# Field-pair products in quads: part sums folded by accumulating transfers within SBUF, inside pairs regrouped, kernel weights in a ring of slots

## The chip, the cores and the metric

One core of one Trainium2 chip. The metric is the device time of one execution in microseconds (us); lower is better. What this kernel's measurement can tell from no change is about 0.2%.

## What is computed

32 embedding rows of 64 numbers are looked up for each of 512 samples. For each of the 496 pairs of fields (i, j) the bilinear form of the two rows with its own 64x64 matrix gives one number; these 496 numbers and 16 dense features go through a perceptron of 512, 256 and 1 units, all in float32:

```
e = stack([tbl_f[ids[:, f]] for f in range(32)], axis=1)      # [512, 32, 64]
z = einsum('bpe,fpe,bpf->bp', e[:, row_idx], kernel, e[:, col_idx])   # 496 pairs
h = relu(concat([z, dense_ctx]) @ W_top1 + b_top1)
h = relu(h @ W_top2 + b_top2)
y = h @ W_top3
```

## The kernel before, in words

The fields are taken in 16 **stages** J of two fields each, 128 rows of the transposed `factor[:, J, :]`. Stages 0 to 2 (small tables) are made by one-hot matmuls (L566, 20.7 us at the start); the other 13 are looked up by 8 indirect transfers each, issued by GpSimd in the order of the stages (L453), then **turned** by four TensorE transposes (L577) and copied to SBUF by ScalarE (L475).

A **block** (m, J) is the work for stage m against stage J. There are 128 of three kinds:

- 88 **pair blocks** (L604, L605): two matmuls of 64 rows by 128 columns that run side by side make u for the four field pairs in a PSUM buffer of `u_ps` (three buffers, NU); VectorE multiplies it by `factor[:, m]` into a slot of `prod` (L540).
- 8 **single blocks** (L601, L602): the pairs inside two stages, by two matmuls of 64 by 64.
- 32 **batch blocks** (L598): the same four pairs with the batch on the partitions; VectorE multiplies (L523), and ScalarE sums over the entries with 16 accumulating activations a block (L483). They need no matmul for the sum.

The other 96 blocks form 46 **rounds** of four strips (two pair blocks, or one and two singles). The entries of a round are summed over the partitions by four matmuls of 128 rows by 32 columns with the 0/1 matrix `sel_sb` into rows of a bank of `z_ps` (L626, a **sum**); a full bank is copied by VectorE (L516). Three banks are made so, the fourth by ScalarE.

`plan` writes out the order of TensorE and VectorE (`steps`) and of ScalarE (`act_steps`) from costs written in the file; the engines then work through their lists in that order and wait on semaphores. SyncE loads the matrices of the blocks in 12 chunks, chunk c once block `edges[c - 2]` is done (L418), then the perceptron's weights (L432 to L436) and the dense rows (L439). At the end TensorE does the first layer (L406, L632), the second (L638, L642) and the third (L647).

Of the kernel before, what the change touches and what calls it, by code (L numbers as in the profile page):

```python
# [16 lines left out]
TS = 4  # L17
XG = 5
NQ = 2
XP = 4  # L20
# [5 lines left out]
DENSE_ROUNDS = 14  # L26
# [3 lines left out]
CHUNKS_AHEAD = 2  # L30


LOOKUP_US, LANDS_US, FIRST_LOOKUP_US = 5.0, 3.5, 9.5
FIRST_HOT_US, HOT_STAGE_US = 8.2, 6.9
TURN_US, COPY_US = 0.6, 0.8
BLOCK_US, SUM_US, SWITCH_US, PRODUCT_US = 0.86, 0.86, 0.17, 1.15
FIRST_WARM, HALF_WARM = 20, 12
REDUCE_US, BANK_US = 3.85, 0.7
BURST_BLOCKS = 4

# [3 lines left out]
FIRST_QUAD = 3  # L44
BATCH_UNITS = {J: (3, 5) if 9 <= J < 15 else (3,) for J in range(6, NJ)}
UNITS_A_BANK = 16
# [6 lines left out]
def dma_stages():  # L53
    return [J for J in range(NJ) if not is_hot(J)]

# [15 lines left out]

def blocks():

    out = []
    for J in range(NJ):
        if J % 4 == 3:
            out += [(J - 3, J - 3), (J - 1, J - 1)]
        units = BATCH_UNITS.get(J, ())  # L80
        others = [m for m in range(J) if m not in units and m - 1 not in units]
        for u, q in enumerate(units):
            first, end = (2 * (len(others) * v // (2 * len(units))) for v in (u, u + 1))
            out += [(q, J), (q + 1, J)] + [(m, J) for m in others[first:end]]
        out += [(m, J) for m in (others[end:] if units else others)]
    return out


def single(block):
    return block[0] == block[1]  # L90


def quad_of(block):

    m, J = block
    q = m - (m - FIRST_QUAD) % 2
    return (q - FIRST_QUAD) // 2 if not single(block) and q in BATCH_UNITS.get(J, ()) else None


def batch_units():  # L100

    return [n for n, b in enumerate(blocks()) if quad_of(b) is not None and (b[0] - FIRST_QUAD) % 2 == 0]


def block_width(block):
    return E if single(block) else P


def strips_of(block):

    m, J = block
    if single(block):
        return [((2 * m, 2 * m + 1), (2 * m + 2, 2 * m + 3))]
    return [((2 * m, j), (2 * m + 1, j)) for j in (2 * J, 2 * J + 1)]


def rounds():


    out, strip = [], STRIPS  # L120
    for n, block in enumerate(blocks()):
        if quad_of(block) is not None:
            continue
        if strip == STRIPS:
            out.append([])
            strip = 0
        out[-1].append((n, strip))
        strip += len(strips_of(block))
        assert strip <= STRIPS
    return out  # L130


def bank_of(g):

    return (0, g) if g < DENSE_ROUNDS else (1 + (g - DENSE_ROUNDS) // 16, (g - DENSE_ROUNDS) % 16)


def last_of_bank(g):
    return g + 1 == len(rounds()) or bank_of(g + 1)[0] != bank_of(g)[0]
# [7 lines left out]
def z_rows():  # L147

    order = field_order()
    row = np.full((NBANK, P), -1, np.int64)  # L150
    for g, parts in enumerate(rounds()):
        k, r = bank_of(g)
        for n, first in parts:
            for s, halves in enumerate(strips_of(blocks()[n])):
                for h, (i, j) in enumerate(halves):
                    row[k, 32 * (first + s) + 2 * r + h] = pair_index(*sorted((order[i], order[j])))
    for u, n in enumerate(batch_units()):
        m, J = blocks()[n]
        for h in range(2):
            for i in range(4):  # L160
                row[NBANK - 1, batch_row(u, h, i)] = pair_index(*sorted((order[2 * m + i], order[2 * J + h])))
    for c in range(STRIPS):
        for i in range(4):
            row[0, 32 * c + 2 * DENSE_ROUNDS + i] = F * (F - 1) // 2 + 4 * c + i
    assert len(batch_units()) == UNITS_A_BANK and bank_of(len(rounds()) - 1) == (NBANK - 2, 15)
    assert sorted(row.ravel()) == list(range(NBANK * P))
    return row


def chunk_edges():  # L170

    edges = [0]
    for size in CHUNK_BLOCKS:
        edges.append(edges[-1] + size)
    while edges[-1] < len(blocks()):
        edges.append(min(edges[-1] + BLOCKS_A_CHUNK, len(blocks())))
    return edges


def columns():  # L180

    return [0] + list(np.cumsum([block_width(b) for b in blocks()]))


def needs(block):

    return block[1] + 1 if single(block) else block[1]


def plan():  # L190
# [4 lines left out]
    landed = {J: FIRST_LOOKUP_US + 2 * LOOKUP_US * (d + 1) + LANDS_US for d, J in enumerate(dma_stages())}  # L195
    landed |= {J: FIRST_HOT_US for J in HOT_STAGES}
    cost = {J: HOT_STAGE_US if is_hot(J) else TURN_US for J in range(NJ)}
    all_rounds, block = rounds(), blocks()
    ends = {parts[-1][0]: g for g, parts in enumerate(all_rounds)}

    steps = [("warm", FIRST_WARM)]
    pe = dve = act = FIRST_HOT_US
    turned, product, act_steps, queue, reduced = {}, {}, [], [], []
    todo, pending, fresh, burst = list(range(NJ)), [], [], 0

    def reduce(until, count):

        nonlocal act
        while queue and (max(act, queue[0]) < until or len(reduced) < count):
            act = max(act, queue.pop(0)) + REDUCE_US  # L210
            act_steps.append(("reduce", len(reduced)))
            reduced.append(act)

    def turn():
        nonlocal pe, act
        J = todo.pop(0)
        steps.append(("turn", J))
        pe = max(pe, landed[J]) + cost[J]
        reduce(pe, len(reduced) + len(queue) - XP)
        act_steps.append(("turn", J))  # L220
        act = turned[J] = max(act, pe) + COPY_US

    def add_sum():
        nonlocal pe, dve
        g = pending.pop(0)
        steps.append(("sum", g))
        pe = max(pe, product[all_rounds[g][-1][0]]) + SUM_US
        if last_of_bank(g):
            steps.append(("bank", bank_of(g)[0]))
            dve = max(dve, pe) + BANK_US  # L230

    for J in HOT_STAGES:
        turn()
    for n in range(len(block)):
        while needs(block[n]) not in turned:
            while len(pending) > 1 and max(pe, product[all_rounds[pending[0]][-1][0]]) + SUM_US <= landed[todo[0]]:
                add_sum()
            turn()
            if needs(block[n]) in turned and pending and product[all_rounds[pending[0]][-1][0]] <= pe:
                add_sum()  # L240
        steps.append(("block", n))
        pe = max(pe, turned[needs(block[n])], product.get(n - NU, 0)) + BLOCK_US
        batch = quad_of(block[n]) is not None
        free = 0
        if batch and len(reduced) + len(queue) >= XP:
            reduce(0, len(reduced) + len(queue) - XP + 1)
            free = reduced[len(reduced) + len(queue) - XP]
        dve = max(dve, pe, free) + PRODUCT_US
        product[n] = dve + 0.2
        if batch:  # L250
            queue.append(product[n])
        burst += 1
        if n in ends:
            fresh.append(ends[n])
        if burst >= BURST_BLOCKS and n + 1 < len(block):
            while todo and landed[todo[0]] <= pe:
                turn()
            pe += SWITCH_US
            while pending:
                add_sum()  # L260
# [446 lines left out]
```

## Time and profile before

| what | value |
|---|---|
| median of 3 runs | 232.1 us (231.85 to 232.16) |
| profiled execution | 231.93 us |
| its span in the trace | 230.0 us (1.93 us lie outside it) |
| PE busy | 220.8 us, 96% |
| DVE busy | 171.8 us, 75% |
| ACT busy | 137.4 us, 60% |
| POOL busy | 101.2 us, 44% |

The profile is of one execution. A matmul of float32 shows as two records, and records of matmuls that run side by side overlap, so the busy time of PE is not the time at its best rate. PE's granted clock is full in every slice.

### The profile page before, as it was taken

How to read it: one execution, taken by the hardware profiler on the slowest of the kernel's cores; microseconds unless marked ns; L12 is line 12 of the kernel's file. 1: busy time of each engine (PE TensorE's matmuls, PEld its weight loads, DVE VectorE, ACT ScalarE, POOL GpSimd, SP SyncE). 2: the span in 40 equal slices, each digit the busy share in tenths (PEclk: the TensorE clock that was granted, in tenths of full speed). 3: DMA queues.
4: the chain of work that ended last, by engine and by line, in shares of the span. 5: the costliest groups of instructions: out<-in, count | busy, mean ns of one | idle time of the engine just before them, and what ended most of it. 6: DMA issues, size and time to landing. Idle time of an engine off the chain costs nothing.

```text
span 230.0 us, 4178 instructions
## 1 busy us (share of the span) xinstructions
PE 220.8 (96%) x1244; PEld 89.7 (39%) x1244; DVE 171.8 (75%) x188; ACT 137.4 (60%) x1049; POOL 101.2 (44%) x108
## 2 busy tenths in 40 slices
PE   7999989899979699999999999998999999999995
PEld 2333333234243335544254444542453333333441
DVE  0899778874959589799899879889988989830100
ACT  0031021101948595999999989999999997010222
POOL 4788777777777777777777740000000000000000
PEclk9999999999999999999999999999999999999999
DMA  6795124421141151151231510300910000000000
GB/s 178 211 297 217 23 51 138 122 70 23 35 154 26 29 157 27 31 161 31 51 139 30 162 25 0 128 1 0 342 34 0 1 3 0 0 3 0 0 0 0
DMA packets 8201, 16.68 MB, mean 73 GB/s; under 512 B 2930, under 2 KB 3318, under 8 KB 8052
## 3 DMA queue, kind: packets, MB, share of 16 engines
q1 hardware_dynamic: 3496, 11.38, 14.9%
q0 software_dynamic: 3328, 3.41, 7.6%
q10 hardware_dynamic: 1356, 1.64, 2.6%
q8 instruction: 10, 0.16, 0.3%
q14 instruction: 11, 0.09, 0.1%
HBM read 16.42 MB, written 0.00 MB: 71 GB/s over the span
## 4 chain that ended last, share of the span: by engine, by line
PE 82%; ACT 13%; DVE 2%; issue 2%; DVEq 0%
PE u_ps L604 27%; PE z_ps L626 16%; ACT early L483 12%; PE u_ps L598 10%; PE u_ps L566 9%; PE u_ps L601 3%; PE u_ps L406 3%; PE t_ps L551 3%; PE t_ps L577 3%; PE u_ps L638 2%; PE t_ps L406 1%; PE u_ps L632 1%; ACT factor L475 1%; PE u_ps L642 1%; PE u_ps L605 1%
## 5 line engine op out<-in xcount | busy, mean ns | idle before, releaser
L483 ACT ACTIVATE early<-early 128x64 f32<-128x64 f32 x512 | 122.3, 246 | 11.6 <-DVE early L523 11.6
L540 DVE TENSOR_TENSOR prod<-u_ps,factor 128x1024 f32<-128x1024 f32 x88 | 102.7, 1217 | 13.3 <-PE u_ps L605 12.9
L483 ACT ACTIVATION_READ_ACCUMULATOR early<-early 128x1 f32 x512 | 98.4, 192 | 0.0
L604 PE MATMUL u_ps<-factor,k_sb 64*128 64x512 f32 x176 | 84.5, 604 | 1.3 <-issue 0.7
L605 PE MATMUL u_ps<-factor,k_sb 64*128 64x512 f32 x176 | 84.7, 605 | 0.0
L453 POOL DMA_INDIRECT gathered<-in_tbl,ids_sb x72 | 67.9, 943 | 21.9 <-issue 21.9
L604 PEld LDWEIGHTS u_ps<-factor,k_sb 64*128 64x128 f32 x176 | 30.1, 186 | 45.5 <-issue 42.5
L626 PE MATMUL z_ps<-prod,sel_sb 128*32 128x512 f32 x368 | 46.5, 601 | 0.0
L523 DVE TENSOR_TENSOR early<-u_ps,quads 128x1024 f32<-128x1024 f32 x32 | 38.0, 1219 | 8.6 <-PE u_ps L598 7.7
L453 POOL DMA_INDIRECT quads<-in_tbl,ids_sb x32 | 33.1, 1035 | 12.0 <-issue 9.4
L598 PE MATMUL u_ps<-k_sb,factor 64*128 64x256 f32 x256 | 31.5, 384 | 2.0 <-ACT factor L475 2.0
L598 PEld LDWEIGHTS u_ps<-k_sb,factor 64*128 64x128 f32 x256 | 23.9, 187 | 15.1 <-issue 8.4
L605 PEld LDWEIGHTS u_ps<-factor,k_sb 64*128 64x128 f32 x176 | 29.6, 186 | 0.0
L510 DVE TENSOR_SCALAR h_sb<-early,hot_rows 128x512 f32<-128x512 int32 x48 | 20.2, 491 | 5.8 <-DMA early<-in_hot_ids 5.8
L475 ACT COPY factor<-t_ps 128x512 f32<-128x512 f32 x13 | 7.4, 569 | 23.8 <-PE t_ps L577 23.8
L566 PE MATMUL u_ps<-h_sb,early 125*64 125x512 f32 x96 | 20.8, 593 | 0.0
L626 PEld LDWEIGHTS z_ps<-prod,sel_sb 128*32 128x32 f32 x368 | 8.5, 108 | 26.5 <-DVE prod L540 10.0
L566 PEld LDWEIGHTS u_ps<-h_sb,early 125*64 125x64 f32 x96 | 6.8, 136 | 13.5 <-issue 6.8
L475 ACT COPY factor<-u_ps 128x512 f32<-128x512 f32 x3 | 1.8, 586 | 13.9 <-PE u_ps L566 13.9
L516 DVE COPY z_sb<-z_ps 128x512 f32<-128x512 f32 x3 | 2.0, 683 | 10.2 <-PE z_ps L626 10.2
L601 PE MATMUL u_ps<-factor,k_sb 64*64 64x512 f32 x16 | 8.5, 611 | 1.2 <-issue 1.2
L491 ACT ACTIVATE h_sb<-t_ps,b_sb 128x512 f32<-128x512 f32 x1 | 0.7, 687 | 14.7 <-PE t_ps L632 14.7
(37 smaller groups left out, 85.1 us busy)
## 6 DMA issues: line engine op xcount, KB each, us to landing
k_sb<-in_kern SPq DMA_DIRECT2D x4, 768.0 KB, 4.3
k_sb<-in_kern SPq DMA_DIRECT2D x4, 736.0 KB, 4.3
early<-in_hot_ids SPq DMA_DIRECT2D x6, 256.0 KB, 5.0
early<-in_tbl ACTq DMA_DIRECT2D x6, 224.0 KB
gathered<-in_tbl,ids_sb POOLq DMA_INDIRECT x72, 2.5
w_sb<-in_w SPq DMA_DIRECT2D x1, 1024.0 KB, 5.9
k_sb<-in_kern SPq DMA_DIRECT2D x1, 704.0 KB, 3.9
quads<-in_tbl,ids_sb POOLq DMA_INDIRECT x32
```

The source lines that it names most:

```text
L453: pool.indirect_dma_start(lookup_sb(J, t)[:, h * E:(h + 1) * E], None, tables[f], bass.IndirectOffsetOnAxis(ap=ids_sb[:, t, f:f + 1], axis=0),
L475: act.copy(factor[:, n, :], turn_ps(n)).then_inc(x_ready, 1)
L483: last = act.activation(one, one, ACT.Copy, accum_out=batch_z[:, 2 * (n % 2) + t, z:z + 1])
L510: dve.tensor_scalar(hot[:, pair % RING, h, :], hot_ids[:, 2 * i + h, :], hot_rows[:, c:c + 1], None, ALU.is_equal).then_inc(hot_ready, 1)
L523: dve.tensor_tensor(batch_prod[:, w % XP, :, :], u_ps[n % NU][:, :, :], by.rearrange("p q t c -> p q (t c)").to_broadcast([P, 2, B]), ALU. ...
L540: dve.tensor_tensor(prod[:, g % TS, s:s + 2, :], u[:, :, :], factor[:, m:m + 1, :].to_broadcast([P, 2, B]), ALU.mult).then_inc(prod_ready, 1)
L566: last = pe.matmul(to[h * E:(h + 1) * E, :], t_raw[:, 2 * i + h, c, :], hot[0:HOT_ROWS, pair % RING, h, :], start=c == 0, stop=c == HOT_CH ...
L598: last = pe.matmul(u[:, h, 4 * E * t:4 * E * (t + 1)], factor[rows, J, b:b + P], k[rows, :], start=True, stop=True)
L601: pe.matmul(u[0:E, 0, :], k[E:P, :], factor[E:P, m, :], start=True, stop=True)
L604: pe.matmul(u[:, 0, :], k[0:E, :], factor[0:E, J, :], start=True, stop=True)
L605: last = pe.matmul(u[:, 1, :], k[E:P, :], factor[E:P, J, :], start=True, stop=True)
L626: last = pe.matmul(z_ps[32 * c:32 * c + 32, :], sel_sb[:, 30 - 2 * r:62 - 2 * r], prod[:, n % TS, c, :], start=r == 0, stop=last_of_bank(n))
```

## The change

- **Quads and folds.** Stages are joined in quads (four fields). From stage 9 on, a quad against stage J that is not a batch block makes two **fold** blocks: the lower 32 entries of all eight pairs, then the upper 32, each a product with `split`, a rearranged copy of the quad's factors. Four fold blocks fill two slots of `prod`; GpSimd then issues a transfer within SBUF that adds the second slot to the first (`accum_op`, 128 rows of 2048 numbers), and one sum takes the place of two. 56 fold blocks make 14 such folds.
- **Inside pairs.** The 8 single blocks go. 8 **next** blocks hold, beside stage m against the first field of J, a pair inside m and one cross pair; 4 **rest** blocks hold the inside and cross pairs that remain, with `swapped`, a copy of two factors with the halves exchanged. Blocks: 24 pair, 8 next, 4 rest, 56 fold, 32 batch, 124 in all. Rounds and their sums: 32 instead of 46.
- **Copies within SBUF.** SyncE makes `split` (8 transfers for each of 6 quads) and `swapped` (2 for each rest block) between its loads.
- **Ring of chunks.** The block matrices lie in 5 slots of 12 blocks instead of all at once; `prod` has 7 slots instead of 4; the one-hot buffers and the tables of the start lie in `prod`; the batch ring has 5 slots, the lookup ring 4.
- **Order.** Half of the first layer (`early`) stands ahead of the last four sums; the reductions of ScalarE are ordered by quarters of a block; batch blocks start at stage 5.

```diff
-DENSE_ROUNDS = 14
+SLOTS = 7
+QUADS = [(0, 1), (3, 4), (2, 5)] + [(J, J + 1) for J in range(6, NJ, 2)]
+ROW_QUADS = [(3, 4), (6, 7)]
+BATCH_FROM = {(3, 4): 5, (6, 7): 11}
+FOLD_FROM = 9
+RESTS = {b[1]: (a, b) for a, b in zip(QUADS[::2], QUADS[1::2])}
+FOLD_QUADS = [q for q in QUADS if q not in ROW_QUADS and q != QUADS[-1]] + [(6, 7)]
...
+    steps += [("early", k) for k in range(NBANK - 2)]
...
+            def swap_fields(i):
+
+                a, b = RESTS[block[rests[i]].J][0]
+                sp.wait_ge(x_ready, rank[b] + 1)
+                if i:
+                    sp.wait_ge(u_ready, rests[i - 1] + 1)
+                sp.dma_start(swapped[0:E, :], factor[E:P, b, :]).then_inc(swapped_in, 16)
+                sp.dma_start(swapped[E:P, :], factor[0:E, a, :]).then_inc(swapped_in, 16)
+
+            def split_quad(i):
+
+                a, b = FOLD_QUADS[i]
+                sp.wait_ge(x_ready, rank[b] + 1)
+                for half in range(2):
+                    for j in range(4):
+                        first = j % 2 * E + half * E // 2
+                        sp.dma_start(split[32 * j:32 * j + 32, i, half, :],
+                                     factor[first:first + E // 2, (a, b)[j // 2], :]).then_inc(split_in[i], 16)
...
+            for c in range(EARLY_CHUNKS, chunks + CHUNKS_AHEAD):
+                while moves and moves[0][0] < edges[c - CHUNKS_AHEAD]:
+                    _, what, i = moves.pop(0)
+                    if what == "rest":
+                        swap_fields(i)
+                    else:
+                        split_quad(i)
+                if c < chunks:
+                    sp.wait_ge(u_ready, edges[c - CHUNKS_AHEAD])
+                    load_chunk(c)
+            assert not moves
             sp.dma_start(w1_sb[:, :, :], w1).then_inc(weights_in, 16)
...
+                elif what == "fold":
+                    r = all_rounds[n]
+                    pool.wait_ge(prod_ready, r.blocks[-1] + 1)
+                    pool.dma_start(prod[:, r.slot % SLOTS, :, :], prod[:, r.other % SLOTS, :, :],
+                                   accum_op=ALU.add).then_inc(folded[n], 16)
...
+                    elif kind == "rest":
+                        pe.wait_ge(swapped_in, 2 * 16 * (rests.index(n) + 1))
+                        a, b = RESTS[J][1]
+                        pe.matmul(u[0:E, 0, :], k[0:E, 0:E], swapped[0:E, :], start=True, stop=True)
+                        pe.matmul(u[E:P, 0, :], k[E:P, E:P], swapped[E:P, :], start=True, stop=True)
+                        pe.matmul(u[0:E, 1, :], k[E:P, 0:E], factor[E:P, b, :], start=True, stop=True)
+                        last = pe.matmul(u[E:P, 1, :], k[0:E, E:P], factor[0:E, a, :], start=True, stop=True)
+                    elif kind == "next":
+                        pe.matmul(u[:, 0, :], k[0:E, :], factor[0:E, J, :], start=True, stop=True)
+                        pe.matmul(u[0:E, 1, :], k[E:P, 0:E], factor[E:P, m, :], start=True, stop=True)
+                        last = pe.matmul(u[E:P, 1, :], k[E:P, E:P], factor[E:P, J, :], start=True, stop=True)
...
+                elif what == "early":
+                    if n == 0:
+                        pe.wait_ge(weights_in, 5 * 16)
+                        pe.wait_ge(dense_in, STRIPS * 16)
+                    pe.wait_ge(z_ready, n + 1)
...
+                    r = all_rounds[n]
+                    first = n == 0 or last_of_bank(n - 1)
+                    if r.folded:
+                        pe.wait_ge(folded[n], 16)
+                    else:
+                        pe.wait_ge(prod_ready, r.blocks[-1] + 1)
```

What moves in the order of the engines, at three places. First TensorE where the hot stages end and the blocks begin, before the change (L604 and L605 are a pair block, L601 and L602 a single block, L577 the transposes of a turn):

```order
L604 MATMUL u_ps<-factor,k_sb 128x512
L605 MATMUL u_ps<-factor,k_sb 128x512
L601 MATMUL u_ps<-factor,k_sb 64x512
L602 MATMUL u_ps<-factor,k_sb 64x512
L577 MATMUL t_ps<-ident,quads 128x128 x8
```

And after it (L814 to L816 are a next block, L818 and L819 a pair block, L784 a turn):

```order
L814 MATMUL u_ps<-factor,k_sb 128x512
L815 MATMUL u_ps<-factor,k_sb 64x512
L816 MATMUL u_ps<-factor,k_sb 64x512
L818 MATMUL u_ps<-factor,k_sb 128x512
L819 MATMUL u_ps<-factor,k_sb 128x512
L818 MATMUL u_ps<-factor,k_sb 128x512
L819 MATMUL u_ps<-factor,k_sb 128x512
L784 MATMUL t_ps<-ident,quads 128x128 x4
```

A next block has three matmuls of two shapes where a pair or a single block has two of one shape.

Second, the end of SyncE's queue, before:

```order
L418 DMA k_sb<-in_kern 128x1408 [waits u_ready]
L418 DMA k_sb<-in_kern 128x1024 [waits u_ready]
L432 DMA w_sb<-in_w 128x2048
L433 DMA w_sb<-in_w 128x1024
L434 DMA w_sb<-in_w 128x2
```

and after (L583 is the load of a chunk, L591 and L592 the swap for the last rest block, L628 on the weights):

```order
L583 DMA k_sb<-in_kern 128x1536 [waits u_ready]
L583 DMA k_sb<-in_kern 128x768 [waits u_ready]
L591 DMA swapped<-factor 64x512 [waits u_ready,x_ready]
L592 DMA swapped<-factor 64x512
L628 DMA w1_sb<-in_w1 128x2048
L629 DMA w2_sb<-in_w2 128x1024
```

The weights now stand behind a swap that waits until block 120 of 0 to 123 is done on TensorE.

Third, the end of TensorE's queue, before (L611 the transposes of the batch bank, L626 sums, L406 and L632 the first layer):

```order
L611 MATMUL t_ps<-ident,batch_z 128x128 x4
L626 MATMUL z_ps<-prod,sel_sb 32x512 x12
L406 MATMUL t_ps<-z_sb,w_sb 128x512 x3
L406 MATMUL u_ps<-z_sb,w_sb 128x512 x6
L626 MATMUL z_ps<-prod,sel_sb 32x512 x4
```

and after (L571 the first layer, L848 sums, L834 the transposes):

```order
L812 MATMUL u_ps<-factor,k_sb 64x512
L571 MATMUL u_ps<-z_sb,w_sb 128x512 x8
L848 MATMUL z_ps<-prod,sel_sb 32x512 x12
L834 MATMUL t_ps<-ident,batch_z 128x128 x4
L848 MATMUL z_ps<-prod,sel_sb 32x512 x4
L571 MATMUL u_ps<-z_sb,w_sb 128x512 x8
```

Eight matmuls of the first layer moved ahead of the last four sums, and with them the wait for the weights and the dense rows.

## Rows read from the trace of the kernel before

**Rows 1.** The page: busy time of each engine, share of the span, instructions.
```profile
PE 220.8 (96%) x1244; PEld 89.7 (39%) x1244; DVE 171.8 (75%) x188; ACT 137.4 (60%) x1049; POOL 101.2 (44%) x108
```

**Rows 2.** The chain that ended last, by line, share of the span.
```profile
PE u_ps L604 27%; PE z_ps L626 16%; ACT early L483 12%; PE u_ps L598 10%; PE u_ps L566 9%; PE u_ps L601 3%; PE u_ps L406 3%; PE t_ps L551 3%; PE t_ps L577 3%; PE u_ps L638 2%; PE t_ps L406 1%; PE u_ps L632 1%; ACT factor L475 1%; PE u_ps L642 1%; PE u_ps L605 1%
```

**Rows 3.** Stretches: PE, PEld, DVE, ACT, POOL busy (instructions), clock, DMA share, GB/s.
```profile
70.00:80.00 10.00, 8.01 (x54) 3.84 (x48) 7.33 (x7) 7.95 (x64) 7.56 (x9) 1.00 0.15 29
180.00:190.00 10.00, 10.00 (x64) 3.80 (x62) 9.19 (x11) 10.00 (x86) 0.00 (x0) 1.00 0.01 2
```

**Rows 4.** The chain in order of time: start us, us, what.
```profile
28.78 0.62 PE u_ps L604
...
45.34 0.72 issue
...
69.73 7.75 ACT early L483 x64
...
136.41 11.46 ACT early L483 x96
```

**Rows 5.** Groups by line and shape: count, busy us, mean ns, idle before.
```profile
L540 DVE TENSOR_TENSOR prod<-u_ps,factor 128x1024 f32<-128x1024 f32 x88 | 102.7, 1217 | 13.3 <-PE u_ps L605 12.9 <-issue 0.3
...
L604 PE MATMUL u_ps<-factor,k_sb 64*128 64x512 f32 x176 | 84.5, 604 | 1.3 <-issue 0.7 <-DVE prod L540 0.6
...
L626 PE MATMUL z_ps<-prod,sel_sb 128*32 128x512 f32 x368 | 46.5, 601 | 0.0
```

**Rows 6.** PE in order of time: start us, us, line, operation, tile, shape, records.
```profile
111.13 0.59 PE L605 MATMUL u_ps<-factor,k_sb 64*128 64x512 f32 x1
...
111.56 0.59 PE L605 MATMUL u_ps<-factor,k_sb 64*128 64x512 f32 x1
...
112.09 0.64 PE L602 MATMUL u_ps<-factor,k_sb 64*64 64x512 f32 x1
...
113.09 1.07 PE L626 MATMUL z_ps<-prod,sel_sb 128*32 128x512 f32 x8
...
114.09 0.64 PE L602 MATMUL u_ps<-factor,k_sb 64*64 64x512 f32 x1
```

**Rows 7.** The end of the chain in order of time.
```profile
201.15 0.59 PE t_ps L611 x4
201.73 2.71 PE z_ps L626 x24
...
207.22 5.15 PE u_ps L406 x12
212.37 1.00 PE z_ps L626 x8
...
219.57 5.15 PE u_ps L638 x12
```

**Rows 8.** VectorE in order of time, a stretch without waits.
```profile
188.50 9.25 DVE L540 TENSOR_TENSOR prod<-u_ps,factor 128x1024 f32<-128x1024 f32 x8 [0.72 <-PE u_ps L605]
```

**Rows 9.** GB/s in 40 slices of 155:205; then transfers: KB each, us to landing.
```profile
GB/s 0 0 0 0 0 167 410 419 397 324 10 0 0 0 0 0 0 0 0 0 7 0 0 0 0 13 0 0 0 0 0 0 0 0 0 0 0 0 13 0
...
w_sb<-in_w SPq DMA_DIRECT2D x1, 1024.0 KB, 5.9
...
ids_sb<-in_ids SPq DMA_DIRECT2D x1, 64.0 KB, 2.0
...
b_sb<-in_b SPq DMA_DIRECT2D x1, 1.0 KB, 5.8
```

**Rows 10.** GpSimd in order of time: the 32nd and the last lookup.
```profile
44.65 0.94 POOL L453 DMA_INDIRECT quads<-in_tbl,ids_sb  x1 [0.31 <-issue]
...
134.51 0.94 POOL L453 DMA_INDIRECT gathered<-in_tbl,ids_sb  x1 [0.30 <-issue]
```

**Rows 11.** SyncE's queue in order of time: first and last weights, dense rows.
```profile
160.73 0.43 SPq L432 DMA_DIRECT2D w_sb<-in_w  x1
...
162.93 0.45 SPq L436 DMA_DIRECT2D b_sb<-in_b  x1
163.43 1.44 SPq L439 DMA_DIRECT2D z_sb<-in_dense  x4
```

More of the change, by code:

```diff
@@ L1 @@
+from collections import namedtuple
 from contextlib import ExitStack
@@ L16 @@
 STRIPS = 4
[L17 to L20, printed above, removed]
+SLOTS = 7
+XG = 4
+XP = 5
 NU = 3
@@ L69, in pair_index, with quad_of @@
     return i * (2 * F - i - 1) // 2 + j - i - 1
+def quad_of(m):
+    return next(q for q in QUADS if m in q)
 def blocks():
-    out = []
+    out, late, early = [], [], 0
     for J in range(NJ):
[L78 to L85, printed above, removed]
@@ L86, in blocks @@
-    return out
[L89 to L97, printed above, removed]
+        units, groups, single = [], [], []
+        for q in QUADS:
+            if q[1] < J:
+                whole = J < FOLD_FROM or (q, J) in WHOLE
+                kind = "batch" if BATCH_FROM.get(q, NJ) <= J else "pairs" if whole else "fold"
+                if kind == "pairs":
+                    single += [[Block(kind, m, J)] for m in q]
+                else:
+                    (units if kind == "batch" else groups).append([Block(kind, q[0], J, half) for half in range(2)])
+            elif q[0] < J:
+                single.append([Block("next" if q[1] == J else "pairs", q[0], J)])
@@ new lines, in blocks @@
+        if J in RESTS:
+            single.append([Block("rest", J, J)])
+        if J >= FOLD_FROM:
+            late += single
+            count = (early + len(late)) // 4 * 4 - early
+            single, late = late[:count], late[count:]
+        early += len(single)
+        others = groups + single
+        for u, unit in enumerate(units):
+            first, end = (len(others) * v // len(units) for v in (u, u + 1))
+            out += unit + sum(others[first:end], [])
+        out += sum([] if units else others, [])
@@ L100, in batch_units @@
+    return out
 def batch_units():
-    return [n for n, b in enumerate(blocks()) if quad_of(b) is not None and (b[0] - FIRST_QUAD) % 2 == 0]
-def block_width(block):
-    return E if single(block) else P
+    return [n for n, b in enumerate(blocks()) if b.kind == "batch" and b.half == 0]
 def strips_of(block):
[L111 to L114, printed above, removed]
+    _, m, J, _ = block
@@ L170, in chunk_edges @@
 def chunk_edges():
-    edges = [0]
-    for size in CHUNK_BLOCKS:
-        edges.append(edges[-1] + size)
+    edges, sizes, second = [0], list(CHUNK_BLOCKS), [n + 1 for n in batch_units()]
     while edges[-1] < len(blocks()):
-        edges.append(min(edges[-1] + BLOCKS_A_CHUNK, len(blocks())))
-    return edges
[L180 to L187, printed above, removed]
+        end = min(edges[-1] + (sizes.pop(0) if sizes else BLOCKS_A_CHUNK), len(blocks()))
+        edges.append(end - (end in second))
@@ L202, in plan @@
+    round_at = {n: g for g, r in enumerate(all_rounds) for n in r.blocks}
+    steps, act_steps, pool_steps = [("warm", FIRST_WARM)], [], []
     pe = dve = act = FIRST_HOT_US
-    turned, product, act_steps, queue, reduced = {}, {}, [], [], []
-    todo, pending, fresh, burst = list(range(NJ)), [], [], 0
[L206 to L212, printed above, removed]
+    pool = FIRST_LOOKUP_US
@@ L241, in plan @@
-        steps.append(("block", n))
[L242 to L247, printed above, removed]
-        dve = max(dve, pe, free) + PRODUCT_US
-        product[n] = dve + 0.2
-        if batch:
-            queue.append(product[n])
+            if block[n].J in turned:
+                add_sums(max(0, len(pending) - 1))
@@ L276, in build @@
     ALU, ACT = mybir.AluOpType, mybir.ActivationFunctionType
-    block, at = blocks(), columns()
+    block = blocks()
     edges = chunk_edges()
```

490 lines of the change are left out of this document (318 added, 172 removed).

## Prediction

> **What bounds the kernel now.** I read the busy shares first: PE 96%, the next engine 75% [rows 1]. The chain agrees: blocks, sums and batch blocks of PE fill it, and the reductions of ScalarE hold 12% [rows 2]. The stretches show two kinds of stage. In most, as 180:190, PE is busy throughout and DVE has 0.8 us of 10 to spare; in 70:80 PE lacks 2 us [rows 3]. There a turn's copy stood behind reductions in ScalarE's list: 7.75 us of them are on the chain, and 11.46 us later [rows 4]. So the kernel is PE's count of work plus some waits, with DVE close behind. What counts is how much PE work goes, and where DVE becomes the limit.
>
> **Unit prices.** Records of a matmul lie 0.43 us apart (111.13 to 111.56), two a block, so a block is 0.86 us of PE, whatever the mean of 604 ns says [rows 5, 6]. A sum, from 113.09 to the next block at 114.09, takes 1.00, of which 0.86 is its own, and the changes of shape around it cost about 0.09 before and 0.25 behind; I take 0.34 for a group of sums [rows 6]. A turn is 0.59 us, as the transposes at 201.15, and after it a block that needs the stage waits for ScalarE's copy, 0.72 us on the chain [rows 4, 7]. On DVE a product reads 1217 ns, but eight in a row take 9.25 us: 7 steps and one whole, so 1.147 us a block [rows 5, 8].
>
> As a test on the kernel before: from the first block at 28.8 [rows 4], 128 blocks (109.7), 42 sums (36.0), 32 groups (10.9), 13 turns (7.7) and the shapes of the single blocks (1) end at 194.1; the trace has 201.15 [rows 7]. 7 us were waits, those on ScalarE's order among them.
>
> **What goes.** 14 sums and 4 blocks less, 15.4 us of PE, and some 5 to 9 groups of sums, 2 to 3 us. Most of the waits on ScalarE should go too: a reduction is now cut in quarters, and the copies stand early in its list (that of stage 13, turned after block 75, waits for the reductions up to a quarter of block 69). But DVE needs 124 x 1.147 = 142 us, so PE's gain can't all be kept.
>
> **What is added.**
> - *Next blocks.* Their three matmuls are of two shapes. Bounds: nothing, if the 64x128 matmul runs beside the two 64x64 ones, as L604 runs beside L605; or a second 0.86 us and two changes of shape, 1.2 us in all. In the rows a matmul of another shape starts only when the earlier shape is through (111.56 to 112.09 is 0.53, not 0.43; single block to sum and back likewise) [rows 6]. I take 1.2 us, 8 times. The page TensorEngine Tiling (Array Packing) of the Trainium skill, section Key Properties, says that a change of the tiling mode drains TensorE; by it this block costs what I take, without it the sum would end some 7 us earlier, and the gaps of 0.1 us in the rows agree, though none shows two shapes at once. A rest block is four 64x64 matmuls in four corners: 0.86 us and 0.2 for the shapes; at the other end, were its corners taken in pairs, another 0.86, four times.
> - *Folds.* No row has an adding transfer. Its size is 1 MB. Lower bound of the time it holds the transfer engines: 1 MB at the 419 GB/s that the weights reach, 2.5 us. Upper bound: two whole transfers of 1 MB (5.9 us to landing) less the 2.0 us that 64 KB take, 7.8 us [rows 9]. I take 5 us, twice the lower end, as both operands are read, and 2 us to land. The page Collectives: The Full Stack of the Trainium skill, section on the bandwidth ceiling, says an add halves the rate because it needs two source reads; no run here shows it yet. GpSimd issues a fold in about the time of a lookup, 1.25 us with its gap [rows 10]. A fold's sum stands 8 to 12 blocks (9 to 14 us) behind its last product, so 1.3 + 7 us hide; if that cover goes, PE waits and DVE after it.
> - *Lookups behind folds.* Stage 6 is issued at 45.6 and a stage takes 10 us, up to 135.5 [rows 10]. Now 9 of the 14 folds stand among the lookups and wait for products. Stage 15 is then issued by about 151 and needed near 157: hidden. Stages 6 to 10 land 2.5 us after issue, within a microsecond or two of PE's arrival: no wait, but no gain either if PE were faster there.
> - *Swaps and splits.* 56 transfers of SyncE, each about 0.45 us to issue [rows 11], 64 or 128 KB, most of them 10 or more blocks ahead of their use. Free, but for one: the last swap waits for block 120, and the weights queue behind it.
> - *ScalarE* has the same 32 reductions at 3.83 us (11.46 for three) [rows 4], 123 us, and starts two units sooner; it ends with room before the batch transposes.
>
> **The sum.**
> 1. Blocks 0 to 55, to the end of turn 11: PE sets it. 56 blocks 48.0, 16 sums 13.7, 12 groups 4.1, 9 turns 5.3, 4 next 4.8, 2 rest 0.4, one copy wait 0.7: 77.0 us from 28.8, so 105.8.
> 2. Blocks 56 to 75: 0.8 for the copy of stage 11; 20 blocks 17.1, 2 next 2.4, 5 sums 4.3, 4 groups 1.4, 2 turns 1.2. PE needs 26.4, DVE 22.9. 133.0.
> 3. Blocks 76 to 119: PE needs 47.3, DVE 44 x 1.147 plus 0.6 for the bank: 51.1. DVE sets it. First product at 134.1, last ends at 185.3.
> 4. The end. Block 119 is on PE at 181.9 to 182.7, a sum to 183.7, block 120 to 184.8. Then two swaps are issued (0.95) and the weights: from the first issue at 160.73 to the landing of the last (issued at 162.93, 5.8 us) is 8.0 us before [rows 9, 11]. They land at 193.9; I add 1.0 for the last fold, issued at the same time (bounds 0 and 2.5). PE is through with block 123 at 190.0 and waits 4.9 us.
> 5. From 194.9: 8 matmuls of the first layer 6.9, three sums 2.7, transposes 0.6, a sum 1.0, 8 more 6.9; from the second layer on 230.0 - 219.6 = 10.4 [rows 7]. 28.5 us: 223.4. The work of this tail is that of before (201.15 to 230.0 is 28.85), in another order.
>
> With the 1.93 us outside the span: **225.3 us**, against the profiled execution's 231.93; the median of before, 232.1, is 0.2 above that execution. I say 225.
>
> **Rivals.**
> - *Next blocks overlap.* 4 x 1.2 fall in part 1 and 2 x 1.2 in part 2, both PE's; part 4 hangs on the weights. 225.3 - 7.2 = 218. For it: tiles that share no rows do run together [rows 6]. Against: the gaps at each change of shape. Chance 0.2.
> - *The folds become the bound (slower).* The first fold is due at about 92, 14 of them follow each other on one queue, and behind the last come 1.2 to issue, 2 to land, two sums 1.9, and 18.9 us of transposes, sum, half the first layer and the rest, 1.9 outside: 118 + 14X for X us of engine time each. It meets 232 at X = 8.2. At the upper row bound of 7.8 the time is 227; at 10 it is 258. So it is slower only if an add costs more than two whole transfers. For it: nothing in the trace bounds the add itself, and chunks and lookups share the engines. Chance 0.1.
> - *The weights cost nothing.* If they land in under 5 us, part 4 loses its wait: 220.4. Against it: the same five transfers took 8 us alone. Chance 0.1.
> - *Waits stay.* The kernel before lost 7 us to waits beyond its count of work. If the buffers between PE and DVE, now nearly equal, lose 5 us, it is 230. For it: in part 3 PE has only 4 us to spare. Chance 0.12, a fifth of it at or above 232.
>
> That the change doesn't do what it says (folds issued so late that each sum waits) is the second rival in another form.
>
> **How the numbers follow.** The forecast has 0.48. A measurement can tell 0.2%, 0.5 us, from no change. Faster: the forecast, the first and third rivals and most of the fourth, 0.87; same 0.03; slower 0.10, nearly all the folds. The range: at the low end overlap of the next blocks and no contention, 217.5; at the high end folds at their upper bound together with waits, 231.
>
> **What would show it.** Right: sums 32 in the profile and PE's busy time down by some 10 us or more; DVE back to back from about 134 to 185; a next block of about 2 us; the weights issued after block 120 and an idle stretch of PE of 4 to 5 us before the first layer. Wrong: next blocks of 0.86; PE idle before sums with a transfer on `prod` as the releaser; folds that hold the engines for over 8 us; ScalarE on the chain ahead of a turn.

## The result, and the profile after

The changed kernel takes **241.3 us** (median of 4 runs, 240.87 to 241.68), the kernel before 232.1: ratio 1.037 [1.032, 1.042]. It is slower; the forecast was 225.0, faster. The profiled execution took 241.18 us, its span is 239.4. Executions of the kernel before fall in two groups, near 232.1 and 233.9 us, and ratios to it carry that scatter; of e1, e5, e8 and e11 one execution in four was over 1.5% above the fastest, and the medians given count it while the ratios leave it out. All sums below are made against that span and the forecast's span of 223.4: **16.0 us** are to be explained.

The page of the changed kernel: busy time of each engine, TensorE's granted clock and the transfer engines in 40 slices of 6 us, and the two queues that carry most ([rows 1] answer to the first line).

```profile
PE 219.4 (92%) x1148; PEld 88.5 (37%) x1148; DVE 165.4 (69%) x176; ACT 138.4 (58%) x1049; POOL 115.5 (48%) x122
...
PEclk9999999999999999999999999999999995579999
DMA  5894117231474641899999698989867999300000
...
q0 software_dynamic: 5344, 18.10, 37.1%
q1 hardware_dynamic: 6440, 15.58, 20.7%
```

TensorE and VectorE are a little less busy than before. New are the transfer engines, mostly full from 96 to 204 us, and a clock of 0.5 of full speed, 1.2 GHz of 2.4, in two slices near the end. What TensorE waited for, by releaser: us in total, times, longest.

```profile
PE u_ps L809 <- DMA swapped<-factor: 5.3, 1, 5.3
PE u_ps L571 <- DMA b_sb<-in_b: 4.7, 1, 4.7
PE t_ps L784 <- DMA gathered<-in_tbl,ids_sb: 1.9, 3, 1.0
PE z_ps L848 <- DMA prod<-prod: 1.7, 2, 1.2
```

Four kinds of transfer, none of which stood in this list before. The transfers' own list has KB each and median us from issue to landing; w1 took 5.9 before [rows 9].

```profile
prod<-prod POOLq DMA_DIRECT2D x14, 1024.0 KB, 9.2
k_sb<-in_kern SPq DMA_DIRECT2D x8, 768.0 KB, 7.5
...
w_sb<-in_w SPq DMA_DIRECT2D x1, 1024.0 KB, 10.8
```

The end, in the chain in order of time (start us, us, what; SPq is the issue of a transfer). [rows 7] show the end before.

```profile
192.64 0.50 SPq L591
...
194.11 0.59 SPq L628
...
197.76 1.83 SPq L631
...
199.64 8.16 DMA b_sb<-in_b
...
208.59 8.96 PE u_ps L571 x16
217.56 2.71 PE z_ps L848 x24
...
221.85 7.06 PE u_ps L571 x16
228.91 5.15 PE u_ps L861 x12
```

The last swap is issued at 192.64, 7.8 us later than forecast; the last weight lands at 207.8; and the first eight matmuls of the first layer take 8.96 us where eight more of the same shape take 7.06 a little later. Stretches of the same time (length, busy PE, PEld, DVE, ACT, POOL, then granted clock, share of the transfer engines, GB/s) show why:

```profile
196.00:200.00 4.00, 0.63 (x4) 0.00 (x0) 1.22 (x1) 1.00 (x9) 0.00 (x0) 0.84 1.06 180
200.00:204.00 4.00, 1.99 (x8) 0.33 (x8) 0.07 (x1) 0.00 (x0) 0.00 (x0) 0.50 0.87 298
204.00:208.00 4.00, 0.00 (x0) 0.00 (x0) 1.16 (x1) 0.00 (x0) 0.00 (x0) 0.50 0.37 123
208.00:212.00 4.00, 3.40 (x4) 1.50 (x5) 0.00 (x0) 0.00 (x0) 0.00 (x0) 0.50 0.01 4
212.00:216.00 4.00, 4.00 (x10) 1.81 (x9) 0.00 (x0) 0.00 (x0) 0.00 (x0) 0.96 0.00 0
```

TensorE had little to do from 196 on, the clock went to its lower level, and it stayed there into the first layer.

**Theories.** A: the traffic of the folds; they fill the transfer engines, and everything else that moves lands late. B: GpSimd's order; lookups stand behind folds that wait for products. C: the end of SyncE's queue; the weights stand behind a swap that waits for block 120. D and E come in with later runs. Ratios are to the kernel before, timed on the same chip. The runs e1 to e4, e5 to e8, e9 to e11 and e12 were on four chips, so differences across these groups are given by the ratios too.

### The profile page after: what moved, and what is told of

It is laid out like the page before. It is cut to its first block, busy times and chain, and to the rows that moved or that the text cites. A ratio compares the mean times of both kernels' runs of the same rounds, so it can differ in the third digit from the quotient of the medians.

```text
span 239.4 us, 4038 instructions
## 1 busy us (share of the span) xinstructions
PE 219.4 (92%) x1148; PEld 88.5 (37%) x1148; DVE 165.4 (69%) x176; ACT 138.4 (58%) x1049; POOL 115.5 (48%) x122
## 3 DMA queue, kind: packets, MB, share of 16 engines
q0 software_dynamic: 5344, 18.10, 37.1%
## 4 chain that ended last, share of the span: by engine, by line
PE 62%; DMA 16%; POOL 7%; issue 7%; DVE 4%; SPq 3%; ACT 1%; DVEq 0%
PE u_ps L818 19%; PE z_ps L848 10%; PE u_ps L773 9%; PE u_ps L571 7%; PE u_ps L804 7%; DMA gathered<-in_tbl,ids_sb 7%; POOL gathered L650 5%; DMA prod<-prod 4%; DMA b_sb<-in_b 3%; DVE prod L749 3%; PE t_ps L784 2%; PE u_ps L861 2%; DMA early<-in_hot_ids 2%; PE u_ps L814 2%; POOL prod L657 2%
## 5 line engine op out<-in xcount | busy, mean ns | idle before, releaser
L818 PE MATMUL u_ps<-factor,k_sb 64*128 64x512 f32 x160 | 79.9, 612 | 0.9 <-ACT factor L677 0.7
L819 PE MATMUL u_ps<-factor,k_sb 64*128 64x512 f32 x160 | 80.6, 616 | 0.0
L749 DVE TENSOR_TENSOR prod<-u_ps,split 128x1024 f32<-128x1024 f32 x56 | 65.0, 1216 | 7.6 <-PE u_ps L819 7.6
L749 DVE TENSOR_TENSOR prod<-u_ps,factor 128x1024 f32<-128x1024 f32 x36 | 42.4, 1218 | 19.4 <-PE u_ps L816 9.1
L818 PEld LDWEIGHTS u_ps<-factor,k_sb 64*128 64x128 f32 x160 | 26.4, 185 | 45.4 <-issue 42.5
L657 POOL DMA_DIRECT2D prod<-prod x14 | 13.1, 937 | 44.2 <-DVE prod L749 44.0
L848 PE MATMUL z_ps<-prod,sel_sb 128*32 128x512 f32 x256 | 32.6, 602 | 1.7 <-DMA prod<-prod 1.7
L819 PEld LDWEIGHTS u_ps<-factor,k_sb 64*128 64x128 f32 x160 | 26.1, 185 | 0.0
L714 DVE TENSOR_SCALAR prod<-early,hot_rows 128x512 f32<-128x512 int32 x48 | 20.1, 489 | 5.9 <-DMA early<-in_hot_ids 5.8
L773 PE MATMUL u_ps<-prod 125*64 125x512 f32 x96 | 20.8, 593 | 0.8 <-DVE prod L714 0.8
L571 PE MATMUL u_ps<-z_sb,w_sb 128*128 128x512 f32 x32 | 16.1, 661 | 4.7 <-DMA b_sb<-in_b 4.7
L773 PEld LDWEIGHTS u_ps<-prod 125*64 125x64 f32 x96 | 8.0, 136 | 13.3 <-issue 7.6
```

What stands on the lines that cost most here:

```text
L571: return pe.matmul(h1_ps(m), w1_sb[:, k, m * P:(m + 1) * P], z_sb[:, k, :], start=k == 0, stop=k == NBANK - 2)
L657: pool.dma_start(prod[:, r.slot % SLOTS, :, :], prod[:, r.other % SLOTS, :, :], accum_op=ALU.add).then_inc(folded[n], 16)
L714: dve.tensor_scalar(hot[:, pair % RING, h, :], hot_ids[:, 2 * i + h, :], hot_rows[:, c:c + 1], None, ALU.is_equal).then_inc(hot_ready, 1)
L749: dve.tensor_tensor(to, u_ps[n % NU][:, :, :], by, ALU.mult).then_inc(prod_ready, 1)
L773: last = pe.matmul(to[h * E:(h + 1) * E, :], t_raw[:, 2 * i + h, c, :], hot[0:HOT_ROWS, pair % RING, h, :], start=c == 0, stop=c == HOT_CH ...
L818: pe.matmul(u[:, 0, :], k[0:E, :], factor[0:E, J, :], start=True, stop=True)
```

## The experiments

**e1_weights_first.** The weights and the dense rows move in SyncE's list from behind the last swap to behind the last chunk, which is issued near 159 us.

```diff
+                if c == chunks:
+                    sp.dma_start(w1_sb[:, :, :], w1).then_inc(weights_in, 16)
...
-            sp.dma_start(w1_sb[:, :, :], w1).then_inc(weights_in, 16)
```

> Changed kernel with one move: the weights and dense rows are issued after the last chunk, ahead of the last swap (about 160 us instead of 194). Theory A (the transfer engines are full from 95 us on; folds, lookups and weights all land late) expects the 1.5 MB only to be moved into the full stretch, delaying folds there: 236 to 240 us. Theory B (GpSimd's order: a fold waiting for its products holds the lookups behind it) expects the loss before block 119 unchanged and the tail shorter, as C. Theory C (the tail is lost to the queue: weights behind a swap that waits for block 120) expects the first layer to start right behind block 123, which now waits only for a swap without weights beside it (198 to 200 us): 229 to 232 us.

Measured: 237.4 us, 1.014 [1.006, 1.022], within A's range and above C's. The first layer no longer waits for weights, but the swap does not go away: it lands 2.64 us late at block 123, and the weights, now beside the folds, make a sum wait 2.86 us for one. There the clock falls too, behind that wait (the columns as above):

```profile
165.00:170.00 5.00, 2.14 (x18) 0.96 (x18) 3.36 (x3) 5.00 (x44) 0.87 (x1) 0.85 1.00 329
170.00:175.00 5.00, 5.00 (x18) 1.87 (x12) 1.39 (x2) 5.00 (x44) 0.00 (x0) 0.50 1.11 252
```

So C holds for a part, and moving traffic into the folds' time costs something there.

**e2_two_swaps.** Two buffers for `swapped`, so a swap waits for the block two before it; the last one and the weights behind it are issued from 159 on.

```diff
-        swapped = sb("swapped", [P, B])
+        swapped = sb("swapped", [P, 2, B])
...
-                if i:
-                    sp.wait_ge(u_ready, rests[i - 1] + 1)
+                if i >= 2:
+                    sp.wait_ge(u_ready, rests[i - 2] + 1)
```

> Changed kernel with two buffers for the swapped factors, so that the last swap no longer waits for block 120 and the weights behind it are issued at about 160 us too. C expects blocks 120 to 123 without a stop (end near 198), the first layer behind them and PE's clock full throughout: 226 to 229 us. A expects part of it given back by later folds: 231 to 236. If the 13.7 us between the forecast start of the first layer (194.9) and the measured one (208.6) are all of this queue, the first layer starts at 198.

Measured: 230.8 us, 0.992 [0.988, 0.995]: 10.5 us less than the changed kernel, and between the ranges of C and A. The first layer starts at 199.3, the clock is full throughout, and waits at sums are now 3.5 us in all, where they were 1.7.

```profile
199.34 7.13 PE L571 MATMUL u_ps<-z_sb,w_sb 128*128 128x512 f32 x16
```

One buffer of 256 KB too few cost 10.5 us. Of these the forecast had counted 4.9 itself, as TensorE's wait for the weights; so 5.6 of the 16.0 us hang on this buffer, and 230.8 is to be held against the 220.4 that the forecast gives without that wait.

**e3_tiny_folds.** The changed kernel, whose folds move 16 of their 2048 numbers a row; GpSimd's order and all waits stay.

```diff
-                    pool.dma_start(prod[:, r.slot % SLOTS, :, :], prod[:, r.other % SLOTS, :, :],
+                    pool.dma_start(prod[:, r.slot % SLOTS, 0, 0:16], prod[:, r.other % SLOTS, 0, 0:16],
```

> Changed kernel, but each fold's transfer moves only 16 of 2048 numbers a row, so most of the upper half sums are left out of the result; every wait and the order of every queue stay. A expects lookups to land in 2.5 to 3 us as before the change, no wait for folded slots, block 119 about 8 us sooner and the weights landing in 8 us: 227 to 231 us. B expects the same waits of GpSimd and turns as late as in the changed kernel: 238 to 241 us.

Measured: 231.4 us, 0.994 [0.990, 0.998]: the traffic of the folds costs 9.9 us in the changed kernel. The end of SyncE's queue is here nearly as I had forecast it: the swap goes out at 189.59, the first layer starts 9.4 us later, and from the first issue of a weight to the landing of the last are 7.1 us, where the changed kernel has 13.7 (194.11 to 207.80).

```profile
189.59 0.50 SPq L591
...
191.06 0.58 SPq L628
...
193.37 4.80 DMA b_sb<-in_b
...
198.95 8.61 PE u_ps L571 x16
```

Turn 11, at 108.53, is no earlier than in the changed kernel (108.17), so what was lost up to there is not the folds'. B falls as a cause of size: the order is the same, and the waits for lookups are 0.6 us.

**e4_plain_copies.** The same bytes, without the add.

```diff
-                                   accum_op=ALU.add).then_inc(folded[n], 16)
+                    pool.dma_start(prod[:, r.slot % SLOTS, :, :], prod[:, r.other % SLOTS, :, :]).then_inc(folded[n], 16)
```

> Changed kernel with the add left out of the folds: each copies its 1 MB over the other slot (the result lacks the lower half sums), same order and waits. If the price of a fold is the add's second read (5.1 us of all engines each in the trace of the changed kernel), a copy holds them about 2.6 us and lands in 5 to 6 us: A expects 231 to 235 us. If adding costs nothing beside moving, 241. B expects 239 to 241.

Measured: 233.6 us, 1.004 [1.000, 1.007]. The transfers' list and GpSimd's queue:

```profile
q0 software_dynamic: 5344, 18.10, 23.6%
...
prod<-prod POOLq DMA_DIRECT2D x14, 1024.0 KB, 4.9
```

The same 18.10 MB count for the copy and for the add, but not the same time. With the 8.3% of e3's queue as the lookups' part (19.0 us of its span of 229.4), a plain copy holds all engines for (0.236 x 231.0 - 19.0) / 14 = 2.5 us, an add for (0.371 x 239.4 - 19.0) / 14 = 5.0. Both are estimates, which take it that the lookups' packets last as long beside the folds as in e3; with nothing taken off for lookups an add is 6.3. Of the 9.9 us, 7.7 (241.3 to 233.6) go with adding in place of copying. The page Collectives: The Full Stack of the Trainium skill, section on the bandwidth ceiling, says of a reduction between cores that its add needs two source reads, and that this halves the rate; these two runs agree with the factor, though they don't show the reads.

**e5_four_corners.** On e2: the 64x128 matmul of a next block as two of 64x64, in PSUM rows 0 to 63 and 64 to 127.

```diff
-                        pe.matmul(u[:, 0, :], k[0:E, :], factor[0:E, J, :], start=True, stop=True)
+                        pe.matmul(u[0:E, 0, :], k[0:E, 0:E], factor[0:E, J, :], start=True, stop=True)
+                        pe.matmul(u[E:P, 0, :], k[0:E, E:P], factor[0:E, J, :], start=True, stop=True)
```

> Two swap buffers, and the first matmul of a next block (64x128) cut into two of 64x64, so that all four corners have one shape; same products. If two shapes can't run side by side (the forecast's 1.2 us a block), a next block falls from 2.06 us to about 1.1, four of them in the PE-bound stretch before turn 11 and two behind it: 4 to 5 us off the 230.8 of the two-swap kernel, 225 to 227 us. If four corners share nothing either, no change: 230 to 231. If the stretch before turn 11 hangs on the lookups instead (turns 8 to 10 within 2 us of their landing), only 1 to 2 us: 229.

Measured: 226.5 us, 0.971 [0.963, 0.979]: 4.3 us less than e2 (4.9 by the ratios). TensorE in order of time, first the changed kernel, where one next block starts at 192.44 and the following one at 194.50:

```profile
192.44 1.12 PE L814 MATMUL u_ps<-factor,k_sb 64*128 64x512 f32 x2
193.49 0.64 PE L815 MATMUL u_ps<-factor,k_sb 64*64 64x512 f32 x1
...
193.97 0.59 PE L815 MATMUL u_ps<-factor,k_sb 64*64 64x512 f32 x1
...
194.50 1.12 PE L814 MATMUL u_ps<-factor,k_sb 64*128 64x512 f32 x2
```

and e5:

```profile
192.54 0.59 PE L815 MATMUL u_ps<-factor,k_sb 64*64 64x512 f32 x1
...
192.97 0.59 PE L815 MATMUL u_ps<-factor,k_sb 64*64 64x512 f32 x1
...
193.40 0.59 PE L815 MATMUL u_ps<-factor,k_sb 64*64 64x512 f32 x1
```

2.06 us against 0.86: here four corners of one shape run at once, and two shapes don't. Eight blocks by 1.2 would be 9.6, and about half of it arrives. That the rest is lost where VectorE or the lookups set the pace is my reading; no run shows it by itself.

**e6_swaps_tiny_folds.** e2 with the small folds of e3 (the same edit).

> Two swap buffers and folds of 16 of 2048 numbers a row (most upper half sums are left out of the result): what the traffic of the folds still costs once the tail is mended. Theory A (full transfer engines) expects the waits of sums and turns before block 119 to go, 3 us by the earlier pair of runs, and the last fold's wait: 226 to 228 us. Theory B (GpSimd's order) expects 230 to 231.

Measured: 224.9 us, 0.965 [0.957, 0.973], of two runs. It is below A's range. With the end of the queue mended, the folds' traffic still costs some 6 us. A and C are therefore both true and partly the same microseconds: of the 9.9 us, about 4 were traffic that struck a chain which needn't have been there. The 16.0 us then fall into 5.6 for the one buffer (e2), 5.9 for the folds' traffic ahead of the end (e2 to e6), and 4.5 that are neither, 224.9 against 220.4.

**e7_swaps_no_splits.** e2 without the 48 transfers into `split`; VectorE multiplies by `factor` instead.

```diff
-                        sp.dma_start(split[32 * j:32 * j + 32, i, half, :],
...
-                            by = split[:, i, half:half + 1, :]
+                            by = factor[:, m:m + 1, :]
```

> Two swap buffers, without the 48 split transfers: fold blocks multiply by the unsplit factors instead (another number in the result for these pairs), everything else as it is. If the splits' 15 us of engine time are what fills the engines beside the folds, lookups of stages 11 to 13 and the fold of sum 24 come sooner: 227 to 229 us. If the folds alone fill them: 230 to 231.

Measured: 231.4 us, 0.993 [0.989, 0.996], as e2. The splits cost nothing, as forecast.

**e8_weights_early.** On e5: the weights are issued ahead of the load of chunk 5, from 45.2 us on, ahead of all folds (the edit of e1 with `c == 5`, the dense rows left at the end).

> Two swap buffers, four corners, and the weights issued at about 56 us, where the engines are 10 to 40% busy, instead of 162 us. A expects the 1.5 MB to leave the full stretch and 1 to 3 us less waiting for sums near 169 and 178 us: 223 to 225 us, 1 to 3 below the four-corner kernel. If those waits are hidden by DVE's queue: the same as the four-corner kernel.

Measured: 225.1 us, 0.964 [0.956, 0.972]. The gain on e5 is within the scatter of the two. TensorE still waits at a sum:

```profile
165.61 1.93 PE L851 MATMUL z_ps<-prod,sel_sb 128*32 128x512 f32 x8 [2.20 <-DMA prod<-prod]
```

and this sum takes 1.93 us where others take 1.07: the clock again, 0.66 on the mean of the 5 us from 165. Two other executions of e8 had a mean clock of 1.00 and took 224.5 and 224.8 us, so this fall doesn't come in each, and is worth under 1 us.

**e9_late_sums.** On e8: one number of the order's costs, the time from a fold's issue to its landing.

```diff
-FOLD_US, FOLDED_US = 1.3, 6.0
+FOLD_US, FOLDED_US = 1.3, 9.5
```

> The kernel of e8_weights_early with the sums of the folded rounds placed later: each stands 11 to 16 blocks behind the product whose fold it reads, where it was 8 to 12. In e8 TensorE stood 2.2 us in front of a sum for a fold (at 166 us). Theory A (the folds take about 9 us to land beside one another, and the order of the sums leaves too little time for that): the wait goes, 222 to 224 us. Theory D (behind block 75 VectorE's products set the pace, and what TensorE waits at a sum it would wait at the next turn or block): the wait moves there, 225 us as e8.

Measured: **220.5 us**, 0.946 [0.941, 0.951], the fastest of all with e12. What TensorE waits for by transfers is now lookups alone:

```profile
PE t_ps L785 <- DMA gathered<-in_tbl,ids_sb: 4.7, 4, 1.9
...
PE t_ps L785 <- DMA quads<-in_tbl,ids_sb: 0.8, 1, 0.8
```

and from 140 on VectorE is busy 44.1 of 45 us:

```profile
140.00:185.00 45.00, 44.80 (x270) 20.47 (x264) 44.10 (x40) 43.99 (x363) 13.24 (x14) 1.00 0.90 197
```

It is A's side, beyond its 222 to 224, and not D's: the wait at the sum is gone and the waits at turns grew to 5.5 us (2.8 in e8). So the waits fell by 0.9 us in all, and the gain is 4.6 us (4.1 by the ratios; 3.6 between the two profiled executions). It isn't the sum of the waits that counts, but where they stand. At the last turn e9 is no earlier than e8 (its last transpose starts at 158.8, in e8 at 158.5). Behind it, where VectorE sets the pace, e8 has VectorE standing for 3.86 us up to 169.35, behind the sum of 165.61 and the blocks that follow it; e9 has no such stop.

**e10_busy_waits.** The changed kernel with filler in its two last waits (the second, of 20 matmuls, ahead of the first layer).

```diff
+                        if n == rests[-1]:
+                            for _ in range(22):
+                                pe.matmul(t_ps[:, :], zeros[:, 0:P], zeros[:, :], start=True, stop=True)
```

> The changed kernel with 22 matmuls of zeros ahead of the block that waits for the last swap, and 20 ahead of the first layer, into a PSUM tile that is free there: TensorE works through most of the two waits of 5.3 and 4.7 us in place of standing still. If the fall of the granted clock from 196 us on follows from those two waits, the granted clock stays at or above 0.9 there, the first layer's 8 matmuls take 6.9 us as in the kernel before (8.96 in the changed one), and the time is 238.5 to 239.5. If the clock falls for another reason (the load of the transfers, the whole chip's work), it falls here too and the time stays at 241.

Measured: 239.3 us, 1.027 [1.021, 1.033]. Stretch and chain:

```profile
200.00:204.00 4.00, 4.00 (x23) 1.44 (x22) 1.21 (x1) 0.00 (x0) 0.00 (x0) 1.00 0.83 288
204.00:208.00 4.00, 3.15 (x15) 1.24 (x13) 0.01 (x1) 0.00 (x0) 0.00 (x0) 1.00 0.39 134
...
208.40 7.11 PE u_ps L571 x16
```

The weights land no earlier, the first layer starts at 208.40 (208.59 in the changed kernel), and it takes 7.11 in place of 8.96. The idle waits, not the load of the transfers, brought the clock down; that cost some 2 us beyond the waits.

**e11_no_folds.** On e8: `FOLD_FROM = 16`, so that all rounds are summed by TensorE, 46 sums in place of 32.

> The kernel of e8_weights_early with the folding undone: every round's products are summed by TensorE, no fold and no split is issued, and the regrouping of the inside pairs, the four equal corners, the two swapped buffers and the early weights stay. Theory A (folding is worth its 14 sums less, of about 1.0 us each, and gives back 2 to 6 us in traffic): e8's 225 plus 14 times 1.0 to 1.3, less 2 to 6, 233 to 241 us where TensorE is the bound; 229 where part of the sums hide behind VectorE. Theory E (all that the folds save goes back into their traffic, and the regrouping with the repairs makes e8's gain): 225 or less.

Measured: 225.6 us, 0.968 [0.961, 0.976]: as e8, against theory A and for E. TensorE is busy in every one of the 50 us from 110 to 160 with the transfer engines at 0.29, where the changed kernel had 47.78 and 0.94:

```profile
110.00:160.00 50.00, 50.00 (x338) 21.45 (x334) 45.28 (x40) 48.16 (x389) 19.51 (x21) 1.00 0.29 81
```

In e8's order the folds give back all that they save; in e9's, 5.1 us are left of it, by the two intervals about 2 us either way.

**e12_lookups_first.** On e9: each fold 4 us later in GpSimd's written order, some lookups ahead of it.

```diff
-            begin = max(pool, folds[0][1]) if folds else NEVER
+            begin = max(pool, folds[0][1] + FOLD_LATE) if folds else NEVER
```

> The kernel of e9_late_sums with each fold put 4 us later in GpSimd's written order, so that the last lookups of stages 13, 14 and 15 come out one fold earlier; turn 13 stands behind block 71 in place of 75, turn 15 behind 91 in place of 95, and sums 20 to 22 one to three blocks later. In e9 TensorE still stands 4.7 us in all in front of turns for lookups that take 7 to 8 us beside the folds. Theory B, kept in a small form (the lookups that stand behind folds on GpSimd cost what is left of those waits): the turns wait 1 to 3 us less, 217.5 to 219.5. Theory D (GpSimd issues lookups and folds one behind the other from 85 to 150 us in any order, and behind block 75 VectorE paces): 220.5 as e9; above 221.5 if the later folds now hold a sum.

Measured: 220.8 us, 0.947 [0.941, 0.953], as e9. The waits for lookups fall from 5.5 to 3.2 us, a sum waits 1.2, and the time stays, as D has it. B is refuted in its small form too: it isn't the order. The chain that ended last, by engine, shows what GpSimd still does:

```profile
POOL 49%; PE 29%; issue 15%; DMA 6%; ACT 0%
```

GpSimd issues lookups and folds one behind the other up to 142.9 us, and nearly half of the chain is this (7% in the changed kernel, 23% in e9). By this chain their number, not their order, sets the first two thirds of e12's time; no run takes some of them away, so this is a reading and not shown.

## Why the prediction was wrong

**The step that failed is step 4 of the sum**, "They land at 193.9; I add 1.0 for the last fold (bounds 0 and 2.5)". From the end of block 120 to the first layer I had 10.1 us; the trace has 16.1, from 192.5 to 208.6. With folds that move nothing the swap is 9.4 us ahead of the first layer (e3), with them 16.0: the term that I put at 1.0 is 6.6. The 1.0 was a fifth of the 5 us that I took for one fold on the engines, and the 8.0 us from the first weight's issue to the last one's landing came from the kernel before, where no fold moves beside them; here they are 13.7. The swap, the weights and the last folds share engines that are full: SyncE's issues stretch from some 0.45 us to 1.8, the swap is 5.3 us late at block 123, the last transfer of the weights needs 8.2 us instead of 5.8. I wrote down that the weights queue behind a swap that waits for block 120, and priced the wait but not that everything in it slows.

The other terms of the 16.0 us:

- *Part 1, +3.0.* Turn 11 ends at 108.8 instead of 105.8. I priced blocks 0 to 55 wholly at TensorE's 0.86. Behind turn 10 the blocks go at VectorE's pace: pair blocks start 1.13 apart (97.91, 99.04, 100.17 and so on to 104.69), and VectorE has no gap from 95.40 to 109.15:

```profile
97.91 0.66 PE L818 MATMUL u_ps<-factor,k_sb 64*128 64x512 f32 x1
...
99.04 0.66 PE L818 MATMUL u_ps<-factor,k_sb 64*128 64x512 f32 x1
...
95.40 2.36 DVE L749 TENSOR_TENSOR prod<-u_ps,split 128x1024 f32<-128x1024 f32 x2 [0.60 <-PE u_ps L819]
97.68 2.34 DVE L749 TENSOR_TENSOR early<-u_ps,quads 128x1024 f32<-128x1024 f32 x2
99.94 9.21 DVE L749 TENSOR_TENSOR prod<-u_ps,split 128x1024 f32<-128x1024 f32 x8
```

  These seven blocks take 7.84 us in place of 6.0, which is 1.8 of the 3.0; turn 11 then waits 0.30 for a lookup, and the rest isn't placed. A run of blocks without sums among them was DVE's, though the part as a whole had room for DVE. e3 shows the same time without the folds' traffic.
- *Parts 2 and 3, +4.7.* Swap 120 goes out at 189.59 in e3 and at 192.64 here: 3.1 is traffic (lookups on the chain that land 7.55 and 8.18 us after issue, ahead of turns 12 and 13, and two sums that wait 1.7); 1.6 I can't place.
- *The clock, +2.1,* not in any of my cases, though the sum itself has TensorE idle for 4.9 us just before the first layer. e10 shows its cause.
- *Behind the first layer, +0.2.*

**Right:** a next block takes 2.06 us, the price I took, and the first rival (0.86) is wrong as built; e5 had to build it. An add holds the engines for 5.0 us, my term, and 6.3 at most (e4); so the second rival in its own form, an add dearer than 8.2 us, is wrong, and the result lies on its side for another reason: 14 adds of 5.0 us don't bound the kernel, they slow the other transfers. Splits and swaps but the last cost nothing (e7). The sums' cover of 8 to 12 blocks was nearly enough: 1.7 us of waits, with landings of 9.2 us where I had 7; it was worth more once other waits were gone (e9). The third rival's wait-free end (weights free) came about in e2, by another way, and at 230.8 us in place of 220.4. The fourth (5 us of waits between TensorE and VectorE) covers part 1's 3.0 us; the waits for transfers in step 4 are of another kind. Most signs that I named for being right came true: 32 sums, a next block of about 2 us, the weights behind block 120, an idle stretch of 4.7 us before the first layer. They showed that the engines do what I said, and couldn't show that it pays.

**The reading that misled.** I took TensorE's busy time as what would fall by 10 us or more. My own sum didn't have that: it takes 17 to 18 us off and puts 9.6 for the next blocks and 0.8 for the rest blocks on, which leaves 7 to 8. It fell by 1.4. A matmul that runs at the lower clock still reads as busy (217.7 in e2, where the clock is full, 219.4 here), and so does one that is held back by VectorE's pace: in the rows above, the blocks 1.13 us apart leave TensorE no idle time.

## What to carry to other kernels

Before weights or other late loads are put behind a transfer that waits for the last work, find out what else is on the transfer engines at that moment: a second small buffer took 10.5 us off here. A fold by an accumulating transfer pays only if its sum stands a full loaded landing behind it (9 us here, not the idle price), and its gain is to be measured against the same kernel without it: of the 12.2 us that e9 gains on the kernel before, 7.1 come without any fold (e11). The two waits of some 5 us on TensorE cost more than they lasted, since what followed ran at the lower clock for a time (some 2 us, e10).

## What the runs showed of the hardware

- An accumulating transfer of 1 MB within SBUF holds the transfer engines for 5.0 us, a plain one for 2.5 (estimates from the queue's shares, e4), at the same counted bytes; landing took 9.2 and 4.9 us beside the same other work.
- The granted clock fell to 0.50 behind idle stretches of 5.3 and 4.7 us in the changed kernel and of 2.9 in e1, and 42 filler matmuls hold it at 1.00 with the transfers unchanged (e10). The first eight matmuls of the first layer took 8.96 us against 7.11.
- SyncE's own issue of one of the five weight transfers took 0.43 to 0.67 us in e3 and up to 1.83 in the changed kernel, where the engines were full. One took 1.90 in e8 too, at 45.2 us, with no fold under way, so full engines aren't shown to be the only cause.
- Four 64x64 matmuls in the four corners, two of them with the same rows as input, took 0.86 us a block, as two of 64x128. The page TensorEngine Tiling (Array Packing) of the Trainium skill, section Key Properties, names the drain at a change of mode; the 1.2 us that went with the second shape agree with it, though no run tells the drain from another reason for not overlapping.
